# A perceiver block on one core: the two layer-0 attentions and the last one rewritten as overlapping steps per token tile, and the batch loop of the cross-attention written out

**Trace summary.** How to read it: one execution, slowest core, us unless ns; L and a number is a source line. 1 busy time by engine, 2 the same in 40 slices (tenths; PEclk the granted TensorE clock), 3 DMA queues, 4 the chain that set the end, 5 groups by cost and what they waited for, 6 DMA issues and landing times. The chain is left out here.

```text
span 1883.8 us, 34953 instructions
## 1 busy us (share of the span) xinstructions
PE 1733.8 (92%) x13132; PEld 1387.1 (74%) x13133; DVE 963.0 (51%) x2045; ACT 620.0 (33%) x848; POOL 453.9 (24%) x430
## 2 busy tenths in 40 slices
PE   8767799999999999879999999999999999997975
PEld 3545567777777777758888888888888888984452
DVE  2534675666666666444544444444444544444265
ACT  1111114655555555203424223242332424221110
POOL 2010005555555555410302103030120302100100
PEclk9787899999999999989999999999999999998977
DMA  7000228999999999600202002020100202002000
GB/s 280 0 1 1 106 77 298 350 344 343 342 339 335 344 340 338 199 0 2 71 6 71 6 1 71 6 71 6 51 26 1 71 6 71 1 16 105 22 1 22
DMA packets 67605, 223.27 MB, mean 119 GB/s; under 512 B 8914, under 2 KB 26578, under 8 KB 57376
## 3 DMA queue, kind: packets, MB, share of 16 engines
q1 hardware_dynamic: 53152, 196.29, 29.2%
q0 software_dynamic: 14336, 25.19, 6.3%
HBM read 208.07 MB, written 21.76 MB: 122 GB/s over the span
## 5 line engine op out<-in xcount | busy, mean ns | idle before, releaser
L1065 PE MATMUL PS<-S_r 128*128 128x256 f32 x2496 | 335.1, 289 | 19.5 <-issue 13.3
L1065 PEld LDWEIGHTS PS<-S_r 128*128 128x128 f32 x2496 | 310.6, 192 | 47.2 <-issue 38.8
L1056 PE MATMUL PS<-S_r 128*128 128x384 f32 (+1 forms) x1536 | 314.2, 355 | 0.0
L1510 PE MATMUL PS<-S_r,R_r 128*128 128x352 f32 x1152 | 298.1, 349 | 1.7 <-DVE R_r L1636 1.7
L1056 PEld LDWEIGHTS PS<-S_r 128*128 128x128 f32 x1536 | 273.2, 192 | 11.0 <-issue 3.1
L1510 PEld LDWEIGHTS PS<-S_r,R_r 128*128 128x128 f32 x1152 | 198.7, 188 | 20.8 <-issue 18.6
L1211 ACT COPY S<-PS 128x512 f32<-128x512 f32 (+1 forms) x128 | 64.4, 503 | 299.2 <-PE PS L1100 299.2
L1002 POOL COPY S<-qbd 128x128 f32 (+1 forms) x32 | 9.4, 295 | 634.3 <-PE PS L1083 613.3
L1264 DVE CUSTOM_DVE_ANT_0 R<-PS,maskadd 128x384 f32<-128x384 f32 (+1 forms) x256 | 136.2, 570 | 29.4 <-PE PS L1083 27.2
L1246 DVE TENSOR_TENSOR R<-PS,vbias 128x256 f32<-128x256 f32 (+1 forms) x208 | 88.2, 424 | 120.3 <-PE PS L1065 116.2
L1533 PE MATMUL PS<-R 128*128 128x512 f32 (+1 forms) x288 | 133.4, 599 | 5.3 <-DVE R L1646 4.8
(11 more groups left out here) (258 smaller groups left out, 2538.1 us busy)
## 6 DMA issues: line engine op xcount, KB each, us to landing
R<-in_w_gu SPq DMA_DIRECT2D x34, 1408.0 KB, 19.3
R<-in_w_dna SPq DMA_DIRECT2D x50, 512.0 KB, 17.5
qbd<-in_w_gu SPq DMA_DIRECT2D x16, 1408.0 KB
S<-in_w_gu SPq DMA_DIRECT2D x16, 1408.0 KB
S<-in_ctxT SPq DMA_DIRECT2D x24, 768.0 KB
R<-in_w_dnb SPq DMA_DIRECT2D x50, 192.0 KB, 18.3
xnT<-in_w_dna SPq DMA_DIRECT2D x16, 512.0 KB
S<-in_ctxT SPq DMA_DIRECT2D x8, 898.0 KB
```

The costliest lines, as they stand in the source:

```text
L1056: last = nc.tensor.matmul(PS[:, bank, 0:n], w3[0][:, cc, f0:f0 + P], x3[i][:, cc, 0:n], start=(cc == 0 and w3 is wkv_hi and x3 is ctx_hi), ...
L1065: last = nc.tensor.matmul(PS[:, bank, 0:256], x3[need][:, cc, k0:k0 + P], w3[1][:, cc, f0:f0 + 256], start=(cc == 0 and w3 is wkv_hi and x ...
L1510: last = nc.tensor.matmul(PS[:, gu, 0:I], x3[:, c, :], w3[:, c, gu, :], start=(c == 0 and x3 is hi[0] and w3 is hi[1]), stop=(c == NC - 1 ...
```

**Old kernel.**

- median of 3 runs: 1879.9 us (1879.2 to 1888.1)
- the profiled execution: 1885.6 us, its span 1883.8 us
- PE busy: 1733.8 us, 92% of the span
- DVE, ACT, POOL busy: 51%, 33%, 24%
- mean granted TensorE clock: 0.952 of 2.4 GHz
- HBM read, written: 208 MB, 22 MB

**Reference program.**

```python
x = x + L0_xattn(ln(x), ctx)      # causal: query i sees context keys 0..i, so 64 keys of 1601
x = x + L0_attn(ln(x))            # q = k = v = per-head x @ Wq, 16 heads of 32
x = x + L0_ffn(ln(x))             # 64 experts, top 8, 2 shared
x = x + L1_xattn(ln(x), ctx)      # 1601 keys, key mask, 8 batches
x = x + L1_attn(ln(x))            # causal, 64 x 64 per head
x = x + L1_ffn(ln(x))             # int8 product: round(lhs/scale) @ round(rhs/scale)

# an attention:
scores = einsum('bqhd,bkhd->bhqk', q, k)
attn = softmax(where(causal, -inf, scores) / sqrt(32))
out = einsum('bhqk,bkhd->bqhd', attn, v).reshape(b, s, 512) @ Wo + bo
```

**Patch.**

1. The first two attentions (`first_pe`, `first_act`, `first_dve`, `first_pool`) and the last one with the int8 product (`last_pe` and its siblings, in the first block now) are written as short steps of one token tile, and each engine has a list of these steps, by hand, in which steps of several tiles alternate. LayerNorm, turning, queries, and (in the second and last attention) keys and values are per tile too, in 128 columns where they had 512. Banks: scores 0 and 1 (one pair), turned P 2 and 3, z 3 and 4 (the second bank of turned P is the first of z), queries 5, turned rows and keys 6, output and values 7.
2. P is divided by its sums (`normed`) before PE turns it; the divide of z goes. ACT copies all of turned P in one instruction; `pT64` has two buffers.
3. P times V is made with v as the weight, 64 x 32, in four groups of 32 columns, so that z arrives turned: z's 4 transposes per tile go, and ACT copies it once.
4. ctx0 and wk are loaded in four quarters each, with a semaphore per quarter, and the key product runs with the quarter as the outer loop; wq is loaded before wv. The constants of the router (`iota128`, `ones`, `upper`, `zero512`) are written by POOL at the start.
5. `Fori` over the batches of the cross-attention becomes a Python `range` on all engines.

The core of the diff:

```diff
+        def p_turned(pe, k):
+            pe.wait_ge(pn_ready, k + 1)
+            if k:
+                pe.wait_ge(pt_act, k)
+            for pr in range(NP):
+                if pr == 4 and k:
+                    pe.wait_ge(zt_ready, k)
+                last = nc.tensor.transpose(PS[:, PT_B + pr // 4, (pr % 4) * P:(pr % 4 + 1) * P],
+                                           s64[k % 2][:, pr, :, :].rearrange("p a b -> p (a b)"), ident[:, :])
+            last.then_inc(pt_made, 1)
+        def p_times_v(pe, k, t):
+            pe.wait_ge(pt_act, k + 1)
+            for g in range(4):
+                for par in range(2):
+                    r = slice(64 * par, 64 * par + 64)
+                    for dc in range(NC):
+                        v0 = (4 * dc + g) * HD
+                        last = nc.tensor.matmul(PS[HD * dc:HD * dc + HD, ZT_B + par, g * S1:(g + 1) * S1],
+                                                v64[r, t, v0:v0 + HD],
+                                                pT64[k % 2][r, 4 * (g // 2) + dc, S1 * (g % 2):S1 * (g % 2) + S1],
                                                 start=True, stop=True)
+            last.then_inc(pv_made, 1)
+        def normed(dve, link, k):
+            dve.wait_ge(p_ready, k + 1)
+            sv = s64[k % 2]
+            link(nc.vector.tensor_reduce(ssum[:, :].rearrange("p (a b) -> p a b", a=NP), sv, AX.X, ALU.add))
+            link(nc.vector.reciprocal(rinv[:, :], ssum[:, :]))
+            nc.vector.tensor_tensor(sv, sv, rinv[:, :].rearrange("p (a b) -> p a b", a=NP).unsqueeze(3)
+                                    .to_broadcast([P, NP, 2, S1]), ALU.mult).then_inc(pn_ready, 1)
...
-            sp.dma_start(ctx0, a["ctx0"]).then_inc(ld_l0kv, 16)
-            sp.dma_start(slot[1][:, :, :], a["l0_wk"]).then_inc(ld_l0kv, 16)
+            for c in range(NC):
+                sp.dma_start(ctx0[:, c, :], a["ctx0"][:, c, :]).then_inc(ld_l0kv[c], 16)
+                sp.dma_start(slot[1][:, c, :], a["l0_wk"][:, c, :]).then_inc(ld_l0kv[c], 16)
...
-            with pe.Fori(0, B - 1) as b:
+            for b in range(B - 1):
                 for dc in range(4):
                     unit(b, dc)
```

More of the change, by code:

```diff
@@ new lines, in out_of, with p_exp @@
+        def out_of(pe, k, t, wo):
+            pe.wait_ge(zt_ready, k + 1)
+            if k:
+                pe.wait_ge(x_ready, k)
+            for jh in range(4):
+                last = nc.tensor.matmul(PS[:, O_B, :], xnT[:, jh, tile(t)], wo[:, jh, :],
+                                        start=(jh == 0), stop=(jh == 3))
+            last.then_inc(pj_made, 1)
+        def p_exp(act, k, scale):
+            act.wait_ge(sm_ready, k + 1)
+            sv = s64[k % 2].rearrange("p a b c -> p (a b c)")
+            nc.scalar.activation(sv, sv, ACT.Exp, scale=scale).then_inc(p_ready, 1)
@@ new lines, in queries @@
+            def queries(L, t):
+                k = NT * L + t
+                pe.wait_ge(xT_ready, k + 1)
+                if k:
+                    pe.wait_ge(q_ready, k)
+                if L == 0:
+                    pe.wait_ge(ld_l0q, 16)
+                    last = features_of_tile(slot[0], t, Q_B)
+                else:
+                    pe.wait_ge(wbd_ready, 4)
+                    pe.wait_ge(k_ready, k)
+                    for dc in range(NC):
+                        last = nc.tensor.matmul(PS[:, Q_B, dc * P:(dc + 1) * P], wbd[:, dc, :], xnT[:, dc, tile(t)],
+                                                start=True, stop=True)
+                last.then_inc(q_made, 1)
@@ L1231, in xattn_act @@
                 ex(0, 0, p)
-            with act.Fori(0, B - 1) as b:
+            for b in range(B - 1):
                 for dc in range(4):
@@ L1346, in xattn_dve @@
                 token(-1, 3, w)
-            with dve.Fori(0, B - 1) as b:
+            for b in range(B - 1):
                 for dc in range(4):
```

968 lines of the change are left out of this document (636 added, 332 removed).

**Effect.**

| | before | after |
|---|---|---|
| median of the runs | 1882.3 us (1879.2 to 1888.1, 4 runs) | 1734.5 us (1733.6 to 1739.4, 4 runs) |
| the profiled execution | 1885.6 us, span 1883.8 | 1739.4 us, span 1737.6 |
| mean granted TensorE clock | 0.952 | 0.986 |

What follows compares the result with a forecast made beforehand. Outside the experts, it took PE's waits on other engines and the lower clock behind them as the bound. Savings of 74 + 23 + 40 = 137 us gave 1749 for the profiled execution, 1743 us for the median, range 1720 to 1790.

Steps and rivals of the forecast that it cites:

- First stage, forecast 74: First two attentions: logits end at 140 us instead of 214, saving 74 us, bounds 45 and 83.
- a tail of 4 us: End of the first stage: of 5.6 us after the last tile's update, 4 not already counted as PE work.
- What stays uncovered: First stage: PE late at some ten places of 0.5 to 1.3 us, plus lower clock; 9 us counted for both.
- the seven of 0.8 us for z's copy: First stage: the second half of turned P waits for z's copy, about 0.8 us, seven times.
- the wait at tile 2 of layer 1: First stage: copy and P times V follow turned P at once there, so PE waits about 1.3 us.
- full packing: Rival for all three parts: waits vanish, work at full clock, 83 + 24 + 48 = 155 us saved, 1725 us; chance 0.15.
- 3 us of slack: First stage, layer 0: DVE needs 12.2 us of PE's 15.3 per tile, so its dearer masked queries stay covered.
- The dear end of 4.0 us: Rival: P times V costs 4.0 us a tile as in the old form, 32 us back, 1775 us; chance 0.07.
- The loop, forecast 23: Cross-attention batch loop written out: 13.3 us of idle at returns and 10 of lower clock saved, bounds 13 and 24.
- The last stage, forecast 40: Last attention with the int8 product: 40 us saved, bounds 48 and 20.
- the clock and handovers: Last stage: 8 us deducted from the 48 us saving that walking the written order gave.
- The slower rival: First and last stage: 128-column products and small groups do not hold the clock, 44 us lost, 1901 us; chance 0.03.

Runs made afterwards that it cites:

- pv_column_inner: The kernel after, with the group of heads as inner loop of P times V, so four products in a row use the same 32 columns; 1750.9 us.
- sums_twice: The kernel after, with the sums of P made twice on DVE for each tile, same result; 1744.3 us.
- first_in_series: The kernel after, with each engine's list of the first two attentions in series, one tile's scores to output before the next; 1864.9 us.
- last_in_series: The kernel after, with the lists of the last attention and the int8 product in series; 1797.9 us.
- unroll_alone: The kernel before, with only the batch loops of the cross-attention written out on all engines; 1863.8 us against 1880.1, ratio 0.9925.
- after_again: The kernel after, unchanged, run once more; 1735.0 us against 1881.5, ratio 0.9221.

**Why the prediction was right, point by point.**

**First stage, forecast 74, measured 84.3.** This is the mis-sized term. The sum of PE's work held: 121 forecast, and 1.5 for a head at the lower level, against 120.3 busy. P times V was taken at 1.2 to 1.3 us a tile and costs 0.86, over eight tiles some 3 us less; the keys with the head were taken at 15.5 and take 16.1. The start, 4.5, is 4.87. What failed is what was added to these: a tail of 4 us that is not PE's work, and behind it "What stays uncovered", ten places of 0.5 to 1.3 us and 4 us for the clock, counted together as 9. For all 13 us the trace has 4.6 us of idle, 4.1 of them in five waits, and nothing for the clock behind the head: 4.9 + 120.3 + 4.6 is the 129.7. In the tail the logits of earlier tiles fill PE, and one wait of 0.68 us is left. Of the named waits, the seven of 0.8 us for z's copy came three times, as 0.36 us inside a turning of P (1.40 us instead of 1.04); and the wait at tile 2 of layer 1 was misread from the order, where `out_t(1, 1)` stands between. But pv_column_inner shows that the clock's part of the deduction was no fancy: a small change in what PE runs is enough for one of these waits to cost 3 us more. The deduction should have stood in the range, as the odds of a tip or two, and not in the value.

The rival "full packing" gave 83 for this stage, and by the number it is what happened here, though with 4.1 us of waits and with less work than I counted. How little room is left on DVE is shown by sums_twice. My statement that DVE has "3 us of slack" in a tile was wrong, and harmless because the price of the masked queries (0.40 a piece against my 0.35) was near.

**That the overlap makes it**: shown for both stages, by first_in_series and last_in_series. But I had taken the new operations as a small gain by themselves (z's turning gone, cheaper P times V), and in series, without scores ahead of time, they end 42 us later than the kernel before. A price list of operations says nothing of the chain that a new order of them makes.

**P times V**: the row of the cross-attention, 0.020 a record, was the right neighbour and still half again too dear (0.0134 measured). With the "same cycling over 32-column groups" I had named the order that matters; pv_column_inner shows that it does, by 2.8 times. The dear end of 4.0 us did not come even in the bad order (2.40).

**The loop, forecast 23, measured 22.1 in the profile.** Both terms hold in the profile: the idle time is gone whole (13.3), the stage runs at 1.00, and the clock's term is 9.1 by unroll_alone against 10. unroll_alone gives the same 22.4 in its profile, so it adds to the other parts without loss. The timed ratio is lower, as told above, and that is the one thing of the prediction left open.

**The last stage, forecast 40, measured 45.6.** The walk gave 48, and 8 us went to "the clock and handovers"; 2.4 were needed. The 4 us wait for the integers is there (3.68), the head is a bit longer than I walked (3.54 us of wait instead of 2.8), and the tail of 11 us is 12.0 (from the end of the last output product at 1723.1 to the last x update at 1735.1). That the right-hand side delays the scores by 1 us did not come true: the masked queries are there at 1650.73 us, and PE, which makes the values of tile 0 meanwhile, takes them at 1653.45. So one stage has the clock's penalty that I gave both, and it lies where the waits of 3.5 us are.

**Untouched stages.** The router's part took 64.9 us in both: the 84.3 us ahead of it arrived whole. The experts took 6.7 us more in the profiled execution, and after_again shows this as spread. My sum had no term for it; "the 74 us arrive whole" could not be checked to better than 10 us by one profile.

**The total.** That 1743 came within 9 us of 1734.5 is in part luck. By stages the profile saved 15 us more than I forecast (10.3, -0.9 and 5.6), and the experts' spread took 6.7 of them back; and the timed gain of the loop alone is below my 23.

**The slower rival.** It wanted the narrow products to lose the clock. They did not: in the first stage of the kernel after the narrow products take 64 us of PE and the 512-column ones 60, and the longest stretch of narrow ones alone (10.0 us, from 89.2 on) has 1.00 like the rest. The rule of the Trainium skill beside it ("TensorE: Matmul & The Clock Gate", "HAM oscillation — how this bites in real kernels") says that narrow products with waits between them fall to the lower clock. The series kernels agree with it (0.67 where waits of 7.2 us on average stand in every tile); the kernel after shows that with few and short waits narrow products among wide ones keep the upper level. By the rule read as one on width the kernel would have taken the 1901 of that rival, and the runs decide against that reading. The 1901 itself was too low for its own case: it leaves out the 44 us of start, waits and tails that my forecast counts beside the 202 us of work (140 + 106 us for the two stages).

**What to carry to other kernels.**

Where one engine at a time is busy and the granted clock is low, sum the slow engine's work at its full-clock prices, walk the new order once, and take the walk's answer as the value; what waits and clock may add belongs in the range unless the walk shows waits of several microseconds. A busy share of 65% does not mean slack: of 9.7 us added to DVE 6.3 came out as waits of PE and 4.4 more as lower clock, and only a run with added work tells. When a single wait is taken away, ask what its engine does in its place, since here the same 3.7 us came back at three successive places, and behind the last of them stood a third engine.

**What the runs showed that I had not expected.**

- A 64x32-weight f32 record of 64 columns costs 0.0134 us when successive products go to different 32-column groups, 0.0375 when four products in a row stay in one, and the 64x128 form cost 0.0625. The order of a loop was worth some 18 us in the 12 tiles.
- The same wait of 1.19 us left the granted clock at 1.00 in one kernel and was followed by 9.3 us at 0.63 in another, whose only difference is the order of the records within P times V.
- The experts' stage, the same instructions in all twelve profiles, took 519.4 to 529.2 us. A difference of a few us between two single profiles has to be looked for in the stage that was changed.
